# Reading replicated rows straight from one scratch copy, and loading layer zero's tile first

### What is the reference?

```python
e = jnp.stack([tbl_0[ids[:, 0]], ..., tbl_38[ids[:, 38]]], axis=1)   # 512 x 39 x 16
h = x = e
for i, (W, b) in enumerate(zip(Ws, bs)):            # three layers, 128 channels each
    z = jnp.einsum('bfd,bgd->bfgd', x, h)
    cur = jax.nn.relu(jnp.einsum('bfgd,fgl->bld', z, W.reshape(39, Fk, 128)) + b[None, :, None])
    if i != n - 1:
        h, direct = cur[:, :64], cur[:, 64:]
    else:
        direct = cur
    outs.append(direct)
z = jnp.concatenate(outs, axis=1).sum(-1)
...                                                  # three dense layers of 512, 256 and 1
```

### Which lines change?

`x_copies` and the two transfers that fill it are gone. A part of `field_x` comes straight from `x_scratch`, in three transfers of 64, 32 and 32 partitions, each of which reads one row stretch of 8 KB over and over. The field that partitions 32 to 95 hold is the one that partitions 0 to 63 held; `w1` and `w2` are laid out by the same `BLOCKS`. In a step, SyncE issues the `pair_x` loads ahead of the `field_x` loads and not behind them.

```diff
-COPIES = 16
-BLOCKS = ((0, HIDDEN, 0), (HIDDEN, P, TILES))
+BLOCKS = ((32, 96, 0), (0, 32, TILES), (96, P, TILES))
...
-        COPY_INC = len(BLOCKS) * 16
-        FIELD_X_INC = 16
+        FIELD_X_INC = len(BLOCKS) * 16
...
-            def copy_x(c, u):
-
-                piece = TILES * COLS // 16
+            def load_field_x(c, u, part):
+
+                t0, n = part * PART * UNIT, PART * UNIT
                 for first, end, row in BLOCKS:
-                    e0, n = first * COPIES // P, (end - first) * COPIES // P
-                    src = bass.AP(x_dram.tensor, (c * ROWS_X + row) * COLS, [[piece, 16], [0, n], [1, piece]])
-                    dst = bass.AP(x_copies.tensor, (c * COPIES + e0) * TILES * COLS,
-                                  [[piece, 16], [TILES * COLS, n], [1, piece]])
-                    sp.dma_start(dst, src).then_inc(x_copied[u], 16)
-
-            def load_field_x(c, u, part):
-
-                t0, n = part * PART * UNIT, PART * UNIT
-                src = bass.AP(x_copies.tensor, c * COPIES * TILES * COLS + t0 * COLS,
-                              [[TILES * COLS, COPIES], [0, P // COPIES], [1, n * COLS]])
-                sp.dma_start(field_x[:, u, t0:t0 + n].rearrange("p t c -> p (t c)"), src
-                             ).then_inc(field_x_loaded[u][part], 16)
+                    src = bass.AP(x_dram.tensor, (c * ROWS_X + row + t0) * COLS, [[0, end - first], [1, n * COLS]])
+                    dst = field_x[first:end, u, t0:t0 + n]
+                    sp.dma_start(dst.rearrange("p t c -> p (t c)"), src).then_inc(field_x_loaded[u][part], 16)
...
                 if s.has(2):
                     wait_counted(s, x_stored[s.u], (s.turn + 2) * STORE_INC)
-                    copy_x(s.c + 2, s.u)
-                if s.has(1) and s.c > 0:
-                    wait_counted(s, x_copied[1 - s.u], ((s.c + 1) // 2 + 1) * COPY_INC)
+
+                    wait_counted(s, *made(s, LAYER[0][-1]))
+                    for part in range(2):
+                        load_pair_x(s.c + 2, part)
                 for part in range(FIELD_PARTS):
                     if s.has(-1):
 
...
                             load_field_x(s.c + 1, 1 - s.u, part)
                 if s.c == CHUNKS - 1:
                     load_top()
-                if s.has(2):
-
-                    wait_counted(s, *made(s, LAYER[0][-1]))
-                    for part in range(2):
-                        load_pair_x(s.c + 2, part)
                 if s.has(3):
                     store_x(s, s.c + 3, 1 - s.u, (s.c + 3) // 2)
```

More of the change, by code:

```diff
@@ L237, in build @@
         x_dram = nc.dram_tensor("x_scratch", (CHUNKS * ROWS_X, COLS), F32, kind="Internal").ap()
-        x_copies = nc.dram_tensor("x_copies", (CHUNKS * COPIES, TILES * COLS), F32, kind="Internal").ap()
         pair_x = sb("pair_x", [ROWS0, TILES0 + 1, COLS])
@@ L315, in build @@
         x_stored = [sem("x_stored0"), sem("x_stored1")]
-        x_copied = [sem("x_copied0"), sem("x_copied1")]
         x_f_loaded = sem("x_f_loaded")
@@ L475, in load_pair_x @@
                              ).then_inc(pair_x_loaded[part], 16)
-            def copy_x(c, u):
-                piece = TILES * COLS // 16
-                for first, end, row in BLOCKS:
-                    e0, n = first * COPIES // P, (end - first) * COPIES // P
-                    src = bass.AP(x_dram.tensor, (c * ROWS_X + row) * COLS, [[piece, 16], [0, n], [1, piece]])
-                    dst = bass.AP(x_copies.tensor, (c * COPIES + e0) * TILES * COLS,
-                                  [[piece, 16], [TILES * COLS, n], [1, piece]])
-                    sp.dma_start(dst, src).then_inc(x_copied[u], 16)
             def load_field_x(c, u, part):
                 t0, n = part * PART * UNIT, PART * UNIT
-                src = bass.AP(x_copies.tensor, c * COPIES * TILES * COLS + t0 * COLS,
-                              [[TILES * COLS, COPIES], [0, P // COPIES], [1, n * COLS]])
-                sp.dma_start(field_x[:, u, t0:t0 + n].rearrange("p t c -> p (t c)"), src
-                             ).then_inc(field_x_loaded[u][part], 16)
+                for first, end, row in BLOCKS:
+                    src = bass.AP(x_dram.tensor, (c * ROWS_X + row + t0) * COLS, [[0, end - first], [1, n * COLS]])
+                    dst = field_x[first:end, u, t0:t0 + n]
+                    sp.dma_start(dst.rearrange("p t c -> p (t c)"), src).then_inc(field_x_loaded[u][part], 16)
             def load_top():
@@ L506, in _ @@
                 load_pair_x(0, part)
-            copy_x(0, 0)
             store_x(BEFORE, 1, 1, 0)
             sp.wait_ge(x_stored[1], STORE_INC)
-            copy_x(1, 1)
             sp.wait_ge(x_in_psum, 1)
@@ L517, in _ @@
             load_pair_x(1, 1)
-            sp.wait_ge(x_copied[0], COPY_INC)
             for part in range(FIELD_PARTS):
@@ L523, in _ @@
             sp.wait_ge(w_lo_ready, 3)
-            sp.wait_ge(x_copied[1], COPY_INC)
             for part in range(FIELD_PARTS):
```

### What does the profiler show before the change?

The page is one execution under the profiler, slowest core; times in us unless marked ns, Lnnn a source line. Parts: engine busy times, 40 slices in busy tenths (PEclk is TensorE's granted clock), DMA queues, the critical chain, the costliest instruction groups (busy, mean ns, idle before and its releaser), DMA issues.

```text
span 740.9 us, 6280 instructions
## 1 busy us (share of the span) xinstructions
PE 629.2 (85%) x2028; PEld 381.0 (51%) x2028; DVE 549.0 (74%) x512; ACT 347.5 (47%) x400; POOL 540.4 (73%) x341
## 2 busy tenths in 40 slices
PE   0249449989899998999898988999898989898998
PEld 0125226655565555556455555556555556555652
DVE  2226539888897969787887969787988979698940
ACT  4124416445464636473454636463645546363522
POOL 6767359969697978879697978779797846464720
PEclk9977859999999999999999999999999999999999
DMA  6589975959697886969596978969696969675200
GB/s 204 153 216 230 229 188 139 222 150 218 180 223 203 204 204 167 241 157 216 162 230 164 217 181 195 230 144 222 180 221 176 237 164 213 175 164 120 61 1 0
DMA packets 61031, 133.43 MB, mean 180 GB/s; under 512 B 37195, under 2 KB 40267, under 8 KB 48630
## 3 DMA queue, kind: packets, MB, share of 16 engines
q1 hardware_dynamic: 54898, 128.11, 71.4%
q0 software_dynamic: 5120, 1.29, 2.1%
q10 hardware_dynamic: 980, 3.63, 1.4%
HBM read 131.06 MB, written 12.42 MB: 194 GB/s over the span
## 4 chain that ended last, share of the span: by engine, by line
DMA 39%; DVE 27%; PE 12%; issue 11%; POOL 6%; SPq 4%; ACT 1%; ACTq 0%; POOLq 0%; DVEq 0%
DMA pair_x<-x_scratch 36%; PE acc L796 9%; DVE z L724 8%; DVE z_lo L733 7%; DVE whole L724 6%; POOL looked_up L385 4%; DVE zp L724 4%; DMA field_x<-x_copies 2%; POOL z_lo L397 2%; SPq L471 2%; SPq L474 1%; DVE sums L740 1%; PE acc L861 1%; SPq L492 1%; DMA looked_up<-in_table,rows_now 1%
## 5 line engine op out<-in xcount | busy, mean ns | idle before, releaser
L397 POOL TENSOR_TENSOR z_lo<-z,z_hi 128x1024 fp32r<-128x1024 f32 (+1 forms) x160 | 382.2, 2390 | 119.7 <-ACT z_hi L605 114.2
L605 ACT ACTIVATE z_hi<-z 128x1024 fp32r<-128x1024 f32 (+1 forms) x160 | 169.4, 1059 | 196.2 <-DVE z L724 165.4
L796 PE MATMUL acc<-whole,w_whole 128*128 128x512 f32 (+1 forms) x544 | 252.5, 599 | 0.0
L796 PE MATMUL acc<-z_hi,w_hi 128*128 128x512 f32 (+1 forms) x480 | 194.6, 487 | 49.8 <-ACT z_hi L605 49.7
L796 PE MATMUL acc<-z_lo,w_hi 128*128 128x512 f32 (+1 forms) x480 | 164.2, 424 | 59.7 <-POOL z_lo L397 33.4
L724 DVE TENSOR_TENSOR whole<-field_x,hidden 128x1024 f32<-128x1024 f32 x128 | 155.4, 1215 | 52.0 <-DMA field_x<-x_copies 50.9
L385 POOL DMA_INDIRECT looked_up<-in_table,rows_now x160 | 155.0, 969 | 31.1 <-issue 24.8
L724 DVE TENSOR_TENSOR z<-field_x,hidden 128x1024 f32<-128x1024 f32 x128 | 155.3, 1214 | 2.2 <-ACT hidden L583 1.7
L796 PE MATMUL acc<-z_hi,w_lo 128*128 128x512 f32 (+1 forms) x480 | 153.9, 403 | 0.0
L796 PEld LDWEIGHTS acc<-whole,w_whole 128*128 128x128 f32 (+1 forms) x544 | 104.4, 192 | 94.0 <-issue 85.5
L796 PEld LDWEIGHTS acc<-z_hi,w_hi 128*128 128x128 f32 (+1 forms) x480 | 92.2, 195 | 114.1 <-issue 83.2
(11 more groups left out here) (39 smaller groups left out, 65.0 us busy)
## 6 DMA issues: line engine op xcount, KB each, us to landing
field_x<-x_copies SPq DMA_DIRECT2D x80, 1024.0 KB, 11.6
pair_x<-x_scratch SPq DMA_DIRECT2D x16, 1170.0 KB
x_copies<-x_scratch SPq DMA_DIRECT2D x32, 320.0 KB, 3.6
pair_x<-x_scratch SPq DMA_DIRECT2D x16, 468.0 KB
pair_x<-x_scratch SPq DMA_DIRECT2D x16, 234.0 KB
field_x<-in_w ACTq DMA_DIRECT2D x2, 1280.0 KB, 9.3
looked_up<-in_table,rows_now POOLq DMA_INDIRECT x160, 7.6
x_scratch<-looked_up SPq DMA_DIRECT2D x32, 40.0 KB, 18.3
```

Source lines behind the costliest of these rows:

```text
L397: nc.gpsimd.tensor_tensor(z_lo[at, LO.slot(s, unit), 0:unit.n], z[at, Z.slot(s, unit), 0:unit.n], z_hi[at, HI.slot(s, unit), 0:unit.n].bit ...
L605: nc.scalar.activation(z_hi[at, slot, 0:unit.n], src, ACT.Copy).then_inc(hi_ready, 1)
L796: done = nc.tensor.matmul(dst, w[at, k], v[at, k], start=start and k == 0, stop=stop and k == unit.n - 1)
```

### What were the times without the change?

| what | value |
|---|---|
| median of three runs | 741.53 us (740.66 to 749.19) |
| the profiled execution | 742.77 us, its span 740.9 us |
| busy: PE, DVE, POOL, ACT | 85%, 74%, 73%, 47% of the span |
| queue of the large loads | 128.11 MB, 71.4% of 16 engines |
| the chain that ended last | DMA `pair_x<-x_scratch` 36%, DVE 27%, PE 12% |
| `field_x<-x_copies` | x80, 1024 KB each, 11.6 us to landing |
| `pair_x<-x_scratch` | x16 of 234, 468 and 1170 KB |
| `x_copies<-x_scratch` | x32, 320 KB each, 3.6 us to landing |
| `x_scratch<-looked_up` | x32 of 40 KB, 18.3 us to landing; x16 of 32 and of 6 KB |

### Faster or slower?

Run time went up by 1.7%.

The changed kernel takes 757.12 us (median of 20 runs, 747.31 to 773.49), the kernel before 742.78 us over as many runs. The ratio is 1.0174, with a 95% interval of 1.0141 to 1.0207: slower by 1.7%. Each ratio in this text compares only the undisturbed executions of both kernels, while each median is over all of them, so a ratio can differ somewhat from the quotient of two medians.

A forecast was written before the change was run, and what follows sets the result against it. The prediction took the transfers of the large loads to bound each 40.7 us step. Moving pair_x first added 16 us, to 757 us, and a guessed 7 us for the single source gave 764 us, range 738 to 806 us.

The forecast's parts named there:

- The ring: Per step: last field_x part releases layer one's rest and layer zero, then pair_x is issued; quiet 7.6 us replaces 6.4.
- order term: pair_x ahead of field_x: a step takes 41.9 us, 1.2 us more; 16 us over some 13 steps.
- the stream stays: Large loads of a step, outside the quiet stretch, still take 34.3 us with pair_x first.
- term for the reads: field_x from one 8 KB source, three transfers per part: a guessed 0.5 us more per step, 7 us.
- The rival: Direct field_x reads bring the stream to 250 GB/s: step 38 us, kernel about 705; chance 0.13 for faster by over 2%.

### Why was the prediction right, and what in it was wrong?

**The main cause of the outcome.** Two large effects nearly cancel. Reading `field_x` straight from the scratch in blocks of 64, 32 and 32 partitions, with the old order of loads, took 681.91 us (0.907 of before). Loading layer zero's tile first, with the copies kept, took 779.35 us (1.049). Both together take 757.12 us (1.017). The new order turns a gain of 60 us into a loss of 14 us. It lengthens the stretch of each step in which no load can be issued, from 6.4 to 7.55 us. A step that begins with `pair_x` also starts more slowly, at about 103 GB/s over its first 4 us against 151 in the kernel before. And with the new order the direct reads run at 210 to 255 GB/s, while with the old one they ran at 269 to 291 in ten of thirteen steps (232 to 241 in the other three). Why the order lowers the rate was not found out.

**The time held by luck, by two errors that cancel.** The forecast was 764 us, in a range of 738 to 806, with a chance of 0.60 on slower by over 2% and 0.27 on within 2%. Measured were 757.12 us and 1.7% slower, with an interval that reaches to 2.1%, so neither of these two is excluded. The forecast was made of +16 us for the order and +7 us for the source. With the copies kept, the order alone costs 37 us. With the new order kept, the source and split give back 22 us (779.35 to 757.12). The sum of the forecast was 23 us, the measured sum is 15.

**The ring was right.** The prediction said that the last part of field_x releases the rest of layer one and layer zero, and that only then is the next large load issued, so that the stretch without loads grows from 6.4 to 7.6 us. Before, 6.4 us pass from the landing of `pair_x` to the next `field_x` issue in each of the steps in which VectorE waits for `pair_x`. In the changed kernel the stretch is 7.55 us, at 3 GB/s in the step read, wherever VectorE waits for the last part (seven of twelve steps), and with the order changed alone it is 7.5 us. Two further runs bear the ring out. With the same loads put between the second and the third part of field_x, where the ring gives the longest quiet stretch, it was some 10 us, and the kernel took 815.93 us (1.099), more than with either other place. With the first 0.7 MB of pair_x in the changed kernel issued after the first unit of layer zero and not the last, it took 711.89 us (0.958): 45 us less, with a quiet stretch of 4.7 us and so some 3 us less in each of 13 steps.

**The size of the order term was too small.** The prediction kept the stream at 34.3 us per step and so got +1.2 us a step, 16 us. With the order alone changed, the last seven steps took 43.4 us each against 40.8 before, 2.6 us more. Of the seven, five had 7.5 us of quiet and 35.1 to 35.8 us of stream. What had failed is "the stream stays": with pair_x first the stream itself is about 1 us longer. Most of that arises at its start: in the first 4 us of a step the transfers moved 93 to 116 GB/s, against 133 to 174 in the kernel before, which makes 0.9 us (an estimate from the means and 216 GB/s). In the other two steps VectorE came late to the last part, after waiting for the one before it, and they took 44.2 and 44.7 us.

**The term for the reads had the wrong sign.** The prediction put +0.5 us a step on the one source and called it a guess, since no row priced it. The runs price it: with the old order this half gives -60 us. The rival that it did name came near in the rate, by another way. It noted that pair_x moved the equivalent of 280 GB/s where field_x moved 216, and said that with reads of 250 GB/s a step would take 38 us and the kernel about 705 us. (By its own terms, 34.3 x 216 / 250 + 7.6, a step is 37.2 us and the kernel about 696 us.) With the old order direct reads did reach 269 to 291 GB/s, but their uncopied source alone does not bring that: with one source and the halves 0 to 63 and 64 to 127 they moved 212 to 219 GB/s and the kernel took 746.96 us (1.012). With 64, 32 and 32 and 16 copies as the source, also in the old order, it took 719.91 us (0.963). The missed step was to look only at where the reads come from, and not at how a part is split into transfers. Whether the number of transfers or the partitions of each do it stays open. The rival also left out the order: with pair_x first the same reads ran at 210 to 255 GB/s.

**The end of the waits for pair_x brought nothing by itself.** They held 36% of the chain before and 1% after. The time went to the waits for field_x, which now hold 38%, because the same queue has to move the same two loads between two releases. With the order changed alone, pair_x held 1% too and field_x 48%, and the kernel was 37 us slower.

### What carries over to other kernels?

When loads and products form a ring through reused buffers, count the time from the last landing to the next issue that the queue can work on. The place of a load in the queue is worth what it does to that stretch, and a wait that vanishes from the chain is worth nothing if the queue is still the ring's longest part. Time the halves of such a change apart: here one half alone was 9% faster and the other 5% slower, and together they looked like a small loss. And for a replicated load, let the pattern begin with a multiple of 16, and try other splits into transfers: here 64, 32 and 32 partitions, the first from 32 to 95, beat the halves cut at 64. Read the rate of the loads and not only the share of busy engines.

### What did the runs show of the hardware?

- A source pattern that began with a dimension of 2 kept 2.2 of 16 DMA engines busy (share 0.14), at 54 GB/s, and the kernel took 1961.75 us. With 8, 4 and 4 the share was 0.57. With 16, 32 or 64 it was about 1.0.
- One transfer of 128 partitions from 16 copies moved 218 to 240 GB/s; two of 64 from one row stretch, split at partition 64, 212 to 219; three of 64, 32 and 32 from one row stretch, the first over partitions 32 to 95, 266 to 293 in 23 of 26 steps without `pair_x` ahead of them, and 232 to 241 in the other three; the same three from 16 copies, 224 to 296. The share was 0.94 to 1.04 in all of them, so a share of 1.0 says nothing of the rate.
- Reading one stretch of 8 KB 32 or 64 times from one place in DRAM cost nothing that these runs can show: with the split of 64, 32 and 32 it took 681.91 us, and 719.91 with 16 copies as the source.
- In the two windows of 1.5 us just after its issue, `pair_x` (a source pattern of 39 by 3 rows, 117 partitions) kept shares of 0.84 and 0.81 of the engines busy. The rule of the Trainium skill, "DMA: Bandwidth & Descriptors", section "Why a DMA increments its semaphore by 16 and not by 1" (the largest number up to 16 that divides the slowest dimension of both patterns), gives 13 of 16 engines for 39 and 117, which is 0.81. The `field_x` reads queued behind it ran at 210 to 255 GB/s.
- TensorE's granted clock fell after a stretch in which it was busy only in part. In the changed kernel it was busy for 2.53 of 4.00 us, and in the next 4 us the mean clock was 0.71 of full speed, a mix of its two levels of 1.2 and 2.4 GHz. These are the two windows:

```profile
354.00:358.00 4.00, 2.53 (x8) 1.13 (x6) 2.11 (x3) 2.20 (x3) 3.14 (x2) 1.00 1.04 250
358.00:362.00 4.00, 3.13 (x9) 2.54 (x10) 2.29 (x3) 1.06 (x1) 1.96 (x3) 0.71 0.94 216
```
